# A wavefront recurrence on one core: how x comes in, how the last image and the last rows go out, and how short diagonals are multiplied

**Profile.** How to read it: one execution, slowest core, us unless ns; L and a number is a source line. 1 busy time by engine, 2 the same in 40 slices (tenths; PEclk the granted TensorE clock), 3 DMA queues, 4 the chain that set the end, 5 groups by cost and what they waited for, 6 DMA issues and landing times.

```text
span 2051.5 us, 50220 instructions
## 1 busy us (share of the span) xinstructions
PE 1834.8 (89%) x20185; PEld 1408.3 (69%) x20185; DVE 1676.0 (82%) x4904; ACT 1302.8 (64%) x2931; POOL 295.5 (14%) x386
## 2 busy tenths in 40 slices
PE   6999999997756864799999999999999999999984
PEld 2444444443322323789999989988899899999873
DVE  4999988876667865688887799999999987888874
ACT  2676777666323323678777776766666677777763
POOL 3343434332111111000000000000000000000000
PEclk9999999999788985799999999999999999999985
DMA  7767676652899997755643333333223334335445
GB/s 310 274 264 271 268 272 268 238 224 82 311 388 395 377 354 203 125 105 103 116 96 76 78 81 83 83 81 78 59 51 67 68 70 86 73 58 105 71 85 110
DMA packets 214619, 333.81 MB, mean 163 GB/s; under 512 B 133744, under 2 KB 170992, under 8 KB 208240
## 3 DMA queue, kind: packets, MB, share of 16 engines
q1 hardware_dynamic: 195760, 238.57, 35.0%
q0 software_dynamic: 16896, 66.85, 17.5%
q10 hardware_dynamic: 1728, 25.17, 2.9%
HBM read 187.76 MB, written 133.96 MB: 157 GB/s over the span
## 4 chain that ended last, share of the span: by engine, by line
PE 27%; DVE 25%; ACT 5%; issue 2%; SPq 1%; POOL 0%; DMA 0%; DVEq 0%
PE gates_ps L1001 19%; DVE kept L1126 5%; ACT tanh_c L1103 4%; DVE cell L1144 4%; DVE h_rows L1163 3%; PE gates_ps L1026 3%; DVE h_split L1175 3%; DVE kept_sum L1131 3%; PE gates_ps L1009 3%; DVE new L1137 3%; PE gates_ps L1022 2%; DVE hsum L1190 2%; DVE h_split L1166 2%; SPq L946 1%; DVE h_split L1154 1%
## 5 line engine op out<-in xcount | busy, mean ns | idle before, releaser
L1001 PE MATMUL gates_ps<-x_split,gate_w_split 128*128 128x26 f16 (+48 forms) x7350 | 526.1, 222 | 14.7 <-issue 10.9
L1001 PEld LDWEIGHTS gates_ps<-x_split,gate_w_split 128*128 128x128 f16 x7350 | 458.9, 98 | 21.2 <-issue 11.9
L240 PE MATMUL conv_ps<-x_in,toep 128*128 128x512 f32 x1024 | 460.4, 603 | 8.4 <-POOL x_in L219 8.0
L1001 PE MATMUL gates_ps<-h_split,gate_w_split 128*128 128x22 f16 (+44 forms) x6942 | 399.9, 208 | 43.9 <-DVE h_split L1166 23.2
L1001 PEld LDWEIGHTS gates_ps<-h_split,gate_w_split 128*128 128x128 f16 x6942 | 341.6, 98 | 60.5 <-DVE h_split L1166 25.1
L240 PEld LDWEIGHTS conv_ps<-x_in,toep 128*128 128x128 f32 x1024 | 190.5, 191 | 231.7 <-issue 219.8
L1103 ACT ACTIVATE tanh_c<-cell 128x36 f32<-128x36 f32 (+31 forms) x490 | 154.9, 316 | 287.5 <-DVE cell L1144 287.2
L1085 ACT ACTIVATE gates<-gates_ps,ps_scale 128x108 f32<-128x108 f32 (+31 forms) x490 | 287.0, 586 | 77.2 <-PE gates_ps L1001 49.8
L1126 DVE TENSOR_TENSOR kept<-gates,cell 128x72 f32<-128x72 f32 (+31 forms) x490 | 213.5, 436 | 66.4 <-ACT gates L1085 62.4
L276 ACT ACTIVATE gate<-conv_ps 64x1024 f32<-64x1024 f32 x128 | 130.4, 1019 | 168.5 <-PE conv_ps L240 167.4
L980 POOL DMA_DIRECT2D out<-h_rows x32 | 38.9, 1215 | 1201.3 <-DVE h_rows L1163 898.2
(11 more groups left out here) (120 smaller groups left out, 2331.8 us busy)
## 6 DMA issues: line engine op xcount, KB each, us to landing
x_in<-x_tiles SPq DMA_DIRECT2D x32, 2312.0 KB, 8.5
out<-h_rows POOLq DMA_DIRECT2D x31, 2048.0 KB, 13.8
conv_scratch<-soft SPq DMA_DIRECT2D x32, 1024.0 KB, 5.0
h_in<-conv_scratch SPq DMA_DIRECT2D x64, 512.0 KB, 5.2
xr_in<-x_res SPq DMA_DIRECT2D x64, 512.0 KB, 6.3
toep<-toeplitz SPq DMA_DIRECT2D x32, 512.0 KB, 9.4
out<-skewed ACTq DMA_DIRECT2D x8, 2048.0 KB, 17.9
out<-skewed_last ACTq DMA_DIRECT2D x4, 2048.0 KB, 18.2
```

What stands on the lines that cost most here:

```text
L240: mm = pe.matmul(conv_ps[m % CONV_RING][:, bb * TILES:(bb + 2) * TILES], toep[g % SLOTS][:, c, right, :], rhs, start=(right == 0), stop=(r ...
L1001: return pe.matmul(gate_ps[g], w_split[:, w_half, part, GATES.index(g), :], rhs, start=start, stop=stop, skip_group_check=True)
```

**Old kernel.**

| What | us |
|---|---|
| Median of 3 executions (2054.74 to 2057.65) | 2055.32 |
| The profiled execution, its own time | 2053.32 |
| Its span in the profile | 2051.5 |
| Stage 3 in it | 781.1 to 2051.5 |
| PE busy in 900 to 1900 of the span (sum of the windows) | 992.4 |
| PEld idle in 786 to 880 with no releaser shown ("issue"), 7 gaps before line 1001 | 11.3 |
| Landing of an adding store of a whole block (2048 KB), median | 13.8 |
| Landing of a quarter of image 3 (2048 KB), median of 4 | 15.6 |

**Computes.**

```python
def col_step(carry, cols):
    h_l, c_l = carry                                  # from the left
    pf0, pf1, pi, po, pc, h_u, c_u = cols             # projections of x, and from above
    f0 = sigmoid(pf0 + h_u @ uf0)
    f1 = sigmoid(pf1 + h_l @ uf1)
    hsum = h_u + h_l
    it = sigmoid(pi + hsum @ ui)
    ot = sigmoid(po + hsum @ uo)
    cp = tanh(pc + hsum @ uc)
    c = f0 * c_u + f1 * c_l + it * cp
    h = ot * tanh(c)
    return ((h, c), (h, c))
...
x = x + conv_layer(group_norm(x))
x = x + lstm_layer(group_norm(x))
```

**Change tried.** Stage 3 reads x in whole rows of 128 positions, with one transfer for images 0 to 2 and one for image 3 (before: one for each image, only the columns that the block uses). The buffer's order becomes image, row, column. Image 3 goes to `out` in 16 pieces of 8 rows, each issued after a load (before: four quarters after the second load). The first block's 8 x 8 corner of x is fetched in stage 2 into `x_first`, from DRAM for images 0 to 2 and by an ACT copy for image 3. Diagonals of up to 10 positions no longer form the sum of their two neighbours: h is rounded straight from the product and both neighbours are multiplied, as for 11 to 72 positions. The last block's adding transfer is cut into rows 0 to 3, rows 4 and 5, and row 6. The zeroing of `h_split` moves from DVE to POOL, ahead of its other memsets, and that of `hsum` goes.

```diff
@@ stage2, sync
+            for image, images in enumerate((2, 1)):
+                sp.wait_ge(stored[image], 16 * 4 * images)
+            for b in range(B - 1):
+                sp.dma_start(keep["x_first"][:, b], out[:, b, 0:T, 0:T]).then_inc(first_loaded, 16)
+            sp.wait_ge(first_loaded, 16 * (B - 1))
@@ stage2, scalar
                 if b == B - 1:
+                    act.copy(keep["x_first"][:, b],
+                             skewed[image][:, 0:T * HW].rearrange("p (r i) -> p r i", i=HW)[:, :, 0:T])
                     break
@@ stage3
-        xhat = [sb(f"xhat{s}", [P, ROWS, B, HW]) for s in range(X2_SLOTS)]
+        xhat = [sb(f"xhat{s}", [P, B, ROWS, HW]) for s in range(X2_SLOTS)]
...
-            return d < DIAGS and not MERGED < diagonal(d)[1] <= DIRECT
+            return d < DIAGS and diagonal(d)[1] > DIRECT
@@ stage3, sync
-                if blk >= X2_SLOTS:
+                if blk > X2_SLOTS:
                     sp.wait_ge(x_lo_ready, last_of_block(blk - X2_SLOTS) + 1)
...
-                for b in range(B - 1):
-                    sp.dma_start(xhat[s][:, 0:rows, b, c0:c1], out[:, b, r0:r0 + rows, c0:c1]
-                                 ).then_inc(x2_loaded[s], 16)
-                last = x2_last[:, r0 * HW:(r0 + rows) * HW].rearrange("p (r i) -> p r i", i=HW)
-                sp.dma_start(xhat[s][:, 0:rows, B - 1, c0:c1], last[:, :, c0:c1]).then_inc(x2_loaded[s], 16)
-
-            load(0)
-            load(1)
-            for q in range(4):
-                r0, r1 = q * HW // 4, (q + 1) * HW // 4
-                sp.dma_start(out[:, B - 1, r0:r1, :].rearrange("c r i -> c (r i)"), x2_last[:, r0 * HW:r1 * HW]
-                             ).then_inc(x2_stored, 16)
-            for blk in range(2, len(blocks)):
-                load(blk)
+                sp.dma_start(xhat[s][:, 0:B - 1, 0:rows, :].rearrange("p b r i -> p b (r i)"),
+                             out[:, 0:B - 1, r0:r0 + rows, :].rearrange("c b r i -> c b (r i)")
+                             ).then_inc(x2_loaded[s], 16)
+                sp.dma_start(xhat[s][:, B - 1, 0:rows, :].rearrange("p r i -> p (r i)"),
+                             x2_last[:, r0 * HW:(r0 + rows) * HW]).then_inc(x2_loaded[s], 16)
+
+            def store(blk):
+                r0 = blk * ROWS
+                sp.dma_start(out[:, B - 1, r0:r0 + ROWS, :].rearrange("c r i -> c (r i)"),
+                             x2_last[:, r0 * HW:(r0 + ROWS) * HW]).then_inc(x2_stored[blk], 16)
+
+            for blk in range(1, len(blocks)):
+                load(blk)
+                if blk <= HW // ROWS:
+                    store(blk - 1)
@@ stage3, gpsimd
+            def pieces(blk):
+                rows = blocks[blk][1]
+                return [(0, rows)] if blk + 1 < len(blocks) else [(0, 4), (4, 6), (6, rows)]
...
-                if blk == 0:
-                    pool.wait_ge(x2_stored, 64)
-                if blk >= HW // ROWS:
+                if blk < HW // ROWS:
+                    pool.wait_ge(x2_stored[blk], 16)
+                else:
...
+            for s in range(2):
+                pool.memset(h_split[s][:], 0.0).then_inc(split_cleared, 1)
...
-                add_rows(blk)
+                for a, z in pieces(blk):
+                    add_rows(blk, a, z)
@@ stage3, scalar
+                if blk:
+                    act.wait_ge(x2_loaded[s], 16 * 2 * (blk // X2_SLOTS + (s > 0)))
+                    x = xhat[s][:, b, 0:rows, c0:c1]
+                else:
+                    x = x_first[:, b]
@@ stage3, vector
-            for t in (cell[0], cell[1], h_split[0], h_split[1], hsum):
+            dve.memset(ones[:], 1.0).then_inc(states_clear, 1)
+            for t in cell:
                 dve.memset(t[:], 0.0)
-            dve.memset(ones[:], 1.0).then_inc(states_clear, 1)
```

More of the change, by code:

```diff
@@ L89, in kept_buffers @@
         "w_full": sb("gate_w_full", [P, NG, P]),
+        "x_first": sb("x_first", [P, B, T, T]),
         "eye": sb("eye", [P, P]),
@@ L536, in stage2 @@
         bias_ready = sem("bias_ready")
+        first_loaded = sem("first_loaded")
         folded = sem("folded")
@@ L811, in stage3 @@
         w_split, w_bias, bias, ps_scale = prepared["w_split"], prepared["w_bias"], prepared["bias"], prepared["ps_scale"]
-        w_full = prepared["w_full"]
+        w_full, x_first = prepared["w_full"], prepared["x_first"]
         ones = sb("ones", [P, 2 * HW], BF16)
-        xhat = [sb(f"xhat{s}", [P, ROWS, B, HW]) for s in range(X2_SLOTS)]
+        xhat = [sb(f"xhat{s}", [P, B, ROWS, HW]) for s in range(X2_SLOTS)]
         h_padded = [sb(f"h_rows{s}", [P, 1 + B * ROWS * HW]) for s in range(H_SLOTS)]
@@ L831, in stage3 @@
         states_clear = sem("states_clear")
+        split_cleared = sem("split_cleared")
         x2_loaded = [sem(f"x2_loaded{s}") for s in range(X2_SLOTS)]
-        x2_stored = sem("x2_stored")
+        x2_stored = [sem(f"x2_stored{q}") for q in range(HW // ROWS)]
         h_added = [sem(f"h_added{s}") for s in range(H_SLOTS)]
@@ L866, in x_row @@
             i0, n = diagonal(d)
-            return xhat[d // ROWS % X2_SLOTS][:, d % ROWS, b0:b1, i0:i0 + n]
+            if d < ROWS:
+                return x_first[:, b0:b1, d, i0:i0 + n]
+            return xhat[d // ROWS % X2_SLOTS][:, b0:b1, d % ROWS, i0:i0 + n]
         def x_half(k, half):
@@ L936, in load @@
                 d0, rows = blocks[blk]
-                c0, c1 = span(blk)
                 s = blk % X2_SLOTS
-                if blk >= X2_SLOTS:
+                if blk > X2_SLOTS:
                     sp.wait_ge(x_lo_ready, last_of_block(blk - X2_SLOTS) + 1)
@@ L968, in clear_left, with add_rows @@
                 pool.memset(h_rows[s][:, :, :, i0:i1], 0.0).then_inc(h_cleared, 1)
-            def add_rows(blk):
-                d0, rows = blocks[blk]
+            def pieces(blk):
+                rows = blocks[blk][1]
+                return [(0, rows)] if blk + 1 < len(blocks) else [(0, 4), (4, 6), (6, rows)]
+            def add_rows(blk, a, z):
+                d0 = blocks[blk][0]
                 s = blk % H_SLOTS
                 r0 = d0 % HW
-                pool.wait_ge(h_done, h_at(last_of_block(blk)))
-                if blk == 0:
-                    pool.wait_ge(x2_stored, 64)
-                if blk >= HW // ROWS:
+                pool.wait_ge(h_done, h_at(last_step_of[d0 + z - 1]))
+                if blk < HW // ROWS:
+                    pool.wait_ge(x2_stored[blk], 16)
+                else:
                     turned = blk - HW // ROWS
                     pool.wait_ge(h_added[turned % H_SLOTS], 16 * (turned // H_SLOTS + 1))
-                pool.dma_start(out[:, :, r0:r0 + rows, :].rearrange("c b r i -> c b (r i)"),
-                               h_rows[s][:, :, 0:rows].rearrange("p b r i -> p b (r i)"), accum_op=ALU.add
+                pool.dma_start(out[:, :, r0 + a:r0 + z, :].rearrange("c b r i -> c b (r i)"),
+                               h_rows[s][:, :, a:z].rearrange("p b r i -> p b (r i)"), accum_op=ALU.add
                                ).then_inc(h_added[s], 16)
+            for s in range(2):
+                pool.memset(h_split[s][:], 0.0).then_inc(split_cleared, 1)
             for s in range(H_SLOTS):
@@ L988, in _ @@
                     clear_left(blk)
-                add_rows(blk)
+                for a, z in pieces(blk):
+                    add_rows(blk, a, z)
             for s in range(H_SLOTS):
-                pool.wait_ge(h_added[s], 16 * sum(blk % H_SLOTS == s for blk in range(len(blocks))))
+                pool.wait_ge(h_added[s], 16 * sum(len(pieces(blk)) for blk in range(s, len(blocks), H_SLOTS)))
         @block.tensor
@@ L1030, in _ @@
                 prev = h_split[(d + 1) % 2]
-                if before[k] is not None:
+                if before[k] is None:
+                    pe.wait_ge(split_cleared, 2)
+                else:
                     pe.wait_ge(h_done, high_at(before[k]))
@@ L1063, in normalise @@
                 s = blk % X2_SLOTS
-                act.wait_ge(x2_loaded[s], 16 * B * (blk // X2_SLOTS + 1))
-                x = xhat[s][:, 0:rows, b, c0:c1]
+                if blk:
+                    act.wait_ge(x2_loaded[s], 16 * 2 * (blk // X2_SLOTS + (s > 0)))
+                    x = xhat[s][:, b, 0:rows, c0:c1]
+                else:
+                    x = x_first[:, b]
                 act.activation(x, x, ACT.Identity, bias=ln[:, 0, b:b + 1], scale=ln[:, 1, b:b + 1]
@@ L1191, in h_sums @@
                                       split[:, :, b0:b1, 1 + j0:1 + j0 + m], ALU.add).then_inc(sums_done, 1)
+            dve.wait_ge(split_cleared, 2)
             kept_parts(0)
```

**After the run.** About level: a run takes 0.24% more time than it did.

The changed kernel is slower: 2057.72 us, median of 20 executions (2052.66 to 2063.94), against 2053.08 us of the kernel before (20, 2047.43 to 2057.65). The ratio is 1.0024 with a 95% interval of 1.0016 to 1.0033. The profiled execution took 2057.68 us, its span is 2055.9 us.

A forecast was written before the change was run, and what follows sets the result against it. PE was taken as nearly always busy from about 880 to 1950 us, with latency bounding stage 3's start, short diagonals and tail. 3.4 + 2 - 1 + 3 + 6.5 + 2 = 16 us gave 2039 us, range 2030 to 2048.

The forecast's parts named there:

- the term for the issue gaps: PE's weight-load waits, 11.3 us in 786 to 880 where transfers are dense: larger packets may take 2 us off.
- The other side: Whole rows nearly double x's bytes, meeting spread stores and adding transfers; gaps and waits over 20 us, 2062 us; slower 0.06.
- The premise: From about 880 to 1950 us PE is nearly always busy at full clock, and the change leaves that work alone.
- Start: Start of stage 3: with x on chip, ACT's first normalisation follows table load and shorter memsets; about 3.4 us gained.
- Second stall: ACT's 2.28 us idle for the third block's x, behind four 2 MB stores: less lies ahead, 2 us gained.
- The charge of 1 us: Second block's load grows to 2 MB and is wanted after the first step: 1 us lost.
- Short diagonals: PE starts 0.2 us earlier but does 24 matmuls: 0.15 us net on some 19 steps, 3 us gained.
- Tail: Last h to span end, 13.9 us: with the last adding transfer cut, some 7 us remain, 6.5 gained.

**Why the prediction was wrong.**

The forecast was 2039 us, 16 us faster; measured were 2057.7 us, 4.6 us slower. **The main cause is the loads of x in whole rows.** With them the queue of the loads moves 73.1 MB in the recurrence in place of 43.8, most of the surplus (18.3 of 29.5 MB) beside short diagonals, where PE goes through its code fastest, and PE's next pieces of code then land late: PE's weight loads stand every 128 matmuls or a multiple of that, with no releaser shown, until 0.8 to 1.7 us after a packet of code has landed. With the loads alone put back to the used columns the changed kernel took 2039.5 us, 18 us less; with whole rows alone put into the kernel before, it took 2065.7 against 2051.6 (some 2.4 us of that a longer wait for x itself, 4.72 in place of 2.28). PE's standing at the ends of pieces of code was 21.2 us before, 38.9 after and 22.8 with the loads put back.

- The step that failed is the term for the issue gaps, the waits of PE's weight loads with no releaser shown: "larger packets may take 2 us off". It was read from packets, and the gaps go by bytes: fewer, larger packets came with 17.7 us more of them. With the same whole rows in 512-byte pieces the kernel still took 2053.1 us and had 34.2 us of gaps. The other side was priced as well (whole rows nearly double the bytes of x and gaps and waits multiply by over 20 us, 2062 us) but held to be unlikely. The gaps had been seen; that they come every 128 matmuls and are code loads had not been asked.
- The premise that the change leaves PE's work from 880 to 1950 us alone failed with it: the gaps in that stretch were 2.7 us before and 10.7 after, at its two ends. (PE was busy there before for 990.5 us of the 1000 from 900 to 1900, by the trace, not 992.4.)
- Start, right: 3.4 us were forecast for having the first block's x on chip and less to zero. PE first takes up x 3.24 us after the stage begins, before 6.9 (781.09 to 787.99): 3.7 us.
- Second stall, right: 2 us were forecast for the third block's x no longer behind four stores; ACT's wait of 2.28 us went, and steps 8 to 10 gained 2.6 us. The charge of 1 us for the second block's larger load came out as a wait of 1.5 us.
- Short diagonals, multiplied without the sum of neighbours, right for the step and wrong for the kernel: 0.15 us a step was forecast, 0.2 us were gained (step 480 to 489: 2.0 us in 9). Yet with these diagonals alone put back the changed kernel took 2052.4 us, not more than the 2057.7, with 29.2 us of gaps in place of 38.9. They lengthen PE's code by 171 matmuls (20185 to 20356) and so move the ends of its pieces against the transfers; that this is why was argued, not shown. So part of the added gaps may take both, whole rows and the longer code; how much of the 9.7 us is noise stays open.
- Tail, near: the 13.9 us from the last h to the end were to become some 7 with the last adding transfer cut in three, and became 8.8, so 5.1 us gained in place of 6.5.
- Stores in 16 pieces: with four quarters in their place the changed kernel took 2065.1 us. The way to a slower kernel that was thought of beforehand counted them against the change; they are a gain.

Without the failed term the forecast's other terms make 13.9 us (3.4 + 2 - 1 + 3 + 6.5), and the changed kernel with its loads put back was 12.1 us faster than before (2051.6 to 2039.5).

A load delayed until the adding transfer is nearly done does not mend it (2053.2 us, 34.7 us of gaps), so meeting that transfer is not most of the cost. What the trace shows is that the packet of code starts late while the engines are full: in the short diagonals of the changed kernel a median of 3.8 us after the piece before it where a gap followed, 1.1 us where none did. Why it has to wait within the engines was not shown: the whole of the queue's packets took 16.7% of the engines' time in stage 3 after and 15.7% before. The Trainium skill (DMA: Bandwidth & Descriptors, Queues, rings and completion order) says that each engine takes turns between its queues a packet at a time, a packet there being typically some 9 to 17 descriptors. By that, smaller packets might let the code through sooner, if they are what the profile counts as packets, which no run shows; 512 bytes in place of 4 KB took 0.16% off, and no run here shows the turns themselves.

**What to carry to other kernels.**

Fewer and larger packets are no gain by themselves where the bytes grow: ask what else travels on the same engines, the program's own code among it. When an engine that issues many short instructions stands for 1 to 4 us with no releaser shown, count the instructions between two such gaps; a constant distance, as the 128 matmuls here, points to a code load, and bytes moved in that stretch can then be on the critical path. Price a change of a load in the stretch where the engine's code runs fastest, not over the whole span.

**What the runs showed of the hardware.**

PE's gaps come at multiples of 128 matmuls with their weight loads (all 170 in eight traces), up to 3.8 us each, and only where PE went through that many in 3.5 to 6 us; with longer steps, from 1000 to 1890 us, none was over 0.4 us. Each ended 0.8 to 1.7 us after a packet of 16.4 KB of code had landed. A lower granted clock goes with them: from step 20 to step 100 of the 490 it was 0.96 before and 0.92 in the changed kernel, from step 400 to step 478 0.92 and 0.88. How much time the clock itself cost was not isolated; the added gaps make up 16.3 of the 18.4 us lost between steps 20 and 478. The windows of the late stretch, from one adding transfer over 16 us of the changed kernel (busy us by engine, PEclk, DMA share, GB/s):

```profile
1976.00:1992.00 16.00, 10.19 (x295) 9.93 (x295) 8.77 (x58) 8.44 (x39) 1.96 (x2) 0.68 0.88 184
1992.00:2004.00 12.00, 11.84 (x410) 11.23 (x408) 9.61 (x70) 8.95 (x47) 0.00 (x0) 0.86 0.02 4
```

With gaps of 2.68, 1.25 and 2.06 us PE was granted 0.68 of full speed, a mix of its levels of 1.2 and 2.4 GHz, and 295 matmuls went through in 16 us; in the 12 us after the transfer, at 0.86, it was 410.
